# Queries of two heads made together on the two 64-row halves of TensorE

## The diff under test

For heads 2 to 15 the absorbed queries of both heads of a pair are made in one place, `queries_two(n + 1)`, between transpose groups 0 and 1 of the odd head n (1, 3, ..., 13). The three passes of the two heads alternate: rows 0 to 63 into `QO`, rows 64 to 127 into a bank of `T`. This takes a place in the order of the banks of `T` (`("qB", n + 2)`). The even heads 2 to 14 make no query any more. Heads 0 and 1 are as before.

```diff
@@ -91,7 +91,10 @@
         if n >= 1:
             t += [("P", n - 1, g) for g in (3, 4, 5, 2, 6)]
             qo += [("V", *x) for x in v_tickets(n - 1)[1]]
-        t += [("P", n, g) for g in (0, 1)]
+        t.append(("P", n, 0))
+        if n % 2 == 1 and n + 2 < H:
+            t.append(("qB", n + 2))
+        t.append(("P", n, 1))
         if n == 1:
             t.append(("wkT", 2))
         if n == 0:
@@ -101,7 +104,7 @@
         if n >= 2:
             qo.append(("o", n - 2))
         qo += [("V", *x) for x in v_tickets(n)[0]]
-        if n + 1 < H:
+        if n + 1 < H and (n == 0 or n % 2 == 1):
             qo.append(("qA", n + 1))
         if n % 2 == 0 and n // 2 + 1 < NP:
             qo.append(("qp", n // 2 + 1))
@@ -122,6 +125,11 @@
 
 
 T_AT, QO_AT, QO_SPLIT_AT, STAGED_AT = bank_order()
+
+
+def by_pairs(n):
+
+    return n >= 3 and n % 2 == 1
 
 
 def freed(key):
@@ -444,7 +452,7 @@
 
         pool.wait_ge(qo_full, max(QO_AT[("V", H // QH - 1, len(V_GROUPS) - 1)], QO_AT[("qp", NP - 1)]) + 1)
         split_expert(3)
-        pool.wait_ge(qo_full, QO_AT[("qA", H - 1)] + 1)
+        pool.wait_ge(t_full, T_AT[("qB", H - 1)] + 1)
         split_expert(4)
 
         pool.wait_ge(scores, 8 * H)
@@ -489,6 +497,10 @@
             else:
                 act.wait_ge(qa0_full, 1)
             act.activation(qT[:, n % 2, 0, :], bank[:, 0:SQ], ACT.Copy).then_inc(signal, 1)
+
+        def qB_hi(n):
+            bank = bank_of(("qB", n))
+            act.activation(qT[:, n % 2, 0, :], bank[:, 0:SQ], ACT.Copy).then_inc(t_hi, 1)
 
         def copy_v(q, g):
             t0, m = V_GROUPS[g]
@@ -587,8 +599,10 @@
             for ticket in v_tickets(n)[0]:
                 copy_v(*ticket)
             probs_hi(n, 0)
-            if n + 1 < H:
+            if n + 1 < H and not by_pairs(n + 1):
                 qA_hi(n + 1)
+            if n + 2 < H and by_pairs(n + 2):
+                qB_hi(n + 2)
             probs_hi(n, 1)
             exponential(n, 1, 0)
             if n == 0:
@@ -702,6 +716,10 @@
                 dve.wait_ge(qa0_hi, 1)
             dve.tensor_tensor(qT[:, n % 2, 1, :], bank[:, 0:SQ], qT[:, n % 2, 0, :].bitcast(F32), ALU.subtract).then_inc(signal, 1)
 
+        def qB_lo(n):
+            bank = bank_of(("qB", n))
+            dve.tensor_tensor(qT[:, n % 2, 1, :], bank[:, 0:SQ], qT[:, n % 2, 0, :].bitcast(F32), ALU.subtract).then_inc(t_free, 1)
+
         def first_values_lo(g):
             t0, m = V_GROUPS[g]
             n = KLAST if t0 == KT - 1 else P
@@ -860,9 +878,11 @@
             exp_shift(n, 1)
             if n == 0:
                 first_values_lo(2)
-            if n + 1 < H:
+            if n + 1 < H and not by_pairs(n + 1):
                 qA_lo(n + 1)
             probs_lo(n, 0)
+            if n + 2 < H and by_pairs(n + 2):
+                qB_lo(n + 2)
             probs_lo(n, 1)
             if n == 0:
                 first_values_lo(3)
@@ -1087,6 +1107,21 @@
             rows = slice(a * DH, (a + 1) * DH)
             split3(bank[:, 0:SQ], lambda s: wkT[rows, s, p, :], lambda m: qp[rows, m, :], ready=ready).then_inc(signal, 1)
 
+        def queries_two(n):
+
+            qo_for(("qA", n))
+            other = bank_for(("qB", n + 1))
+            p = n // 2
+            group = next(i for i, (j, m) in enumerate(WKT_GROUPS) if j <= p < j + m)
+            pe.wait_ge(t_free, T_AT[("wkT", group)] + 1)
+            pe.wait_ge(qo_free, freed(("qp", p)))
+            for i, (s, m) in enumerate(PASSES):
+                for a, bank in enumerate((QO, other)):
+                    rows = slice(a * DH, (a + 1) * DH)
+                    last = pe.matmul(bank[:, 0:SQ], wkT[rows, s, p, :], qp[rows, m, :], start=(i == 0), stop=(i == 2))
+                    if i == 2:
+                        last.then_inc((qo_full, t_full)[a], 1)
+
         def q_dot_bk(i):
 
             if i:
@@ -1138,7 +1173,9 @@
             u = 2 * n + qt
             ready = {}
             if qt == 0 and c == 0:
-                if n:
+                if by_pairs(n):
+                    pe.wait_ge(t_free, T_AT[("qB", n)] + 1)
+                elif n:
                     pe.wait_ge(qo_free, freed(("qA", n)))
                 else:
                     pe.wait_ge(qa0_hi, 1)
@@ -1268,8 +1305,10 @@
             score_chunk(n, 1, 2)
             score_chunk(n, 1, 3)
             transpose_probs(n, 0)
-            if n + 1 < H:
-                queries(n + 1)
+            if n == 0:
+                queries(1)
+            elif by_pairs(n + 2) and n + 2 < H:
+                queries_two(n + 1)
             transpose_probs(n, 1)
             if n == 0:
                 first_values(3)
```

## What the kernel has to compute

```python
q = einsum('bsd,dhf->bshf', layernorm(x), Wq) + bq
k = einsum('bsd,dhf->bshf', ctx, Wk) + bk
v = einsum('bsd,dhf->bshf', ctx, Wv) + bv
scores = einsum('bqhf,bkhf->bhqk', q / sqrt(64), k)
probs = softmax(scores, axis=-1)
x = x + tanh(g_xattn) * (einsum('bqhf,hfd->bqd', einsum('bhqk,bkhf->bqhf', probs, v), Wo) + bo)
x = x + tanh(g_ffn) * ffn(layernorm(x))
```

## Where the time went without the edit

| what | value |
|---|---|
| time, median of 3 runs | 268.38 us (268.08 to 269.88) |
| the profiled execution's own time | 268.7 us |
| its span on the slowest core | 266.9 us |
| TensorE matmul busy | 254.0 us, 95% |
| VectorE busy | 207.6 us, 78% |
| ScalarE busy | 175.0 us, 66% |
| granted TensorE clock, mean per core | 0.987 to 1.000 |
| TensorE's share of the chain that ended last | 81% |

### Its profile

How to read it: one execution, slowest core, us unless ns; L and a number is a source line. 1 busy time by engine, 2 the same in 40 slices (tenths; PEclk the granted TensorE clock), 3 DMA queues, 4 the chain that set the end, 5 groups by cost and what they waited for, 6 DMA issues and landing times.

```text
span 266.9 us, 5248 instructions; the slowest of 8 cores (262.7 to 266.9 us)
## 1 busy us (share of the span) xinstructions
PE 254.0 (95%) x1835; PEld 233.6 (88%) x1835; DVE 207.6 (78%) x520; ACT 175.0 (66%) x368; POOL 108.2 (41%) x118
## 2 busy tenths in 40 slices
PE   5799999999999999999999999999998999889995
PEld 4588789999999999999999999999986888889994
DVE  2357998878887988787879887878779799539975
ACT  2225776777677667776777777777775767446763
POOL 4179871333333545151518060615194427440000
PEclk9959999999999999999999999999999999999999
DMA  4696000000140020000000200000004020200000
GB/s 92 186 240 100 2 2 4 0 0 2 25 139 0 4 81 0 2 1 2 0 2 0 82 2 0 2 0 4 0 19 145 2 81 2 81 2 0 4 1 20
DMA packets 11657, 8.91 MB, mean 33 GB/s; under 512 B 1566, under 2 KB 11120, under 8 KB 11632
## 3 DMA queue, kind: packets, MB, share of 16 engines
q1 hardware_dynamic: 11312, 8.44, 12.3%
q10 hardware_dynamic: 320, 0.14, 0.2%
HBM read 8.45 MB, written 0.13 MB: 32 GB/s over the span
## 4 chain that ended last, share of the span: by engine, by line
PE 81%; DVE 7%; DMA 4%; ACT 3%; issue 1%; POOL 1%; SPq 1%; DVEq 0%; POOLq 0%
PE S L1039 25%; PE PV L1184 16%; PE T L1161 16%; PE QO L1039 9%; PE S L1320 4%; DMA ctx_raw<-in_ctx 4%; PE QO L1194 2%; DVE cmax L754 2%; PE T L1320 2%; PE PV L1352 2%; ACT probs L538 1%; DVE probsT L750 1%; PE QO L1352 1%; POOL w_over L413 1%; DVE dsum L772 1%
## 5 line engine op out<-in xcount | busy, mean ns | idle before, releaser
L1039 PE MATMUL S<-ctxT,qT 128*128 128x512 f32 (+2 forms) x384 | 90.5, 365 | 0.6 <-ACT probs L538 0.6
L524 ACT ACTIVATE probsT<-T 128x512 fp32r<-128x512 f32 x94 | 56.4, 601 | 44.2 <-PE T L1161 44.1
L754 DVE TENSOR_REDUCE cmax<-S 128x1 f32<-128x512 f32 (+2 forms) x128 | 70.2, 568 | 17.3 <-PE S L1039 15.7
L1039 PEld LDWEIGHTS S<-ctxT,qT 128*128 128x128 f32 x384 | 63.1, 194 | 7.2 <-ACT probs L538 0.8
L1161 PE MATMUL T<-ident,probs 128*128 128x128 f32 (+1 forms) x406 | 63.2, 275 | 2.2 <-DVE probsT L750 1.9
L425 POOL TENSOR_TENSOR vs<-vstage,ones 128x512 fp32r<-128x512 f32 (+1 forms) x24 | 23.2, 968 | 97.0 <-ACT vstage L500 97.0
L750 DVE TENSOR_TENSOR probsT<-T,probsT 128x512 fp32r<-128x512 f32 x94 | 62.3, 679 | 0.0
L538 ACT ACTIVATE probs<-S,shift 128x802 f32<-128x802 f32 x64 | 59.0, 929 | 0.5 <-DVE shift L768 0.2
L1184 PE MATMUL PV<-probsT,vs 128*128 128x256 f32 (+1 forms) x416 | 57.0, 284 | 0.1
L1161 PEld LDWEIGHTS T<-ident,probs 128*128 128x128 f32 (+1 forms) x406 | 48.5, 140 | 9.6 <-DVE probsT L750 2.6
L1184 PEld LDWEIGHTS PV<-probsT,vs 128*128 128x128 f32 (+1 forms) x416 | 51.4, 188 | 0.6 <-issue 0.3
(11 more groups left out here) (182 smaller groups left out, 308.9 us busy)
## 6 DMA issues: line engine op xcount, KB each, us to landing
w_raw<-in_L_ffn_routed_gate SPq DMA_DIRECT2D x7, 176.0 KB, 2.3
w_raw<-in_L_ffn_routed_up SPq DMA_DIRECT2D x7, 176.0 KB, 2.4
wo<-in_L_xattn_Wo SPq DMA_DIRECT2D x2, 512.0 KB, 11.9
w_raw<-in_L_ffn_routed_down SPq DMA_DIRECT2D x14, 64.0 KB, 2.2
ctx_raw<-in_ctx SPq DMA_DIRECT2D x3, 256.0 KB, 8.7
wq_raw<-in_L_xattn_Wq SPq DMA_DIRECT2D x1, 448.0 KB, 10.0
probs<-in_L_xattn_bk SPq DMA_DIRECT2D x1, 448.0 KB, 10.8
wk_raw<-in_L_xattn_Wk SPq DMA_DIRECT2D x1, 448.0 KB, 8.3
```

The source lines that it names most:

```text
L524: act.activation(probsT[:, n % 2, 0, kt:kt + 4, qt * P:(qt + 1) * P], bank.rearrange("p (m q) -> p m q", m=4), ACT.Copy).then_inc(signal, 1)
L754: dve.tensor_reduce(cmax[:, qt, c:c + 1], S[:, c, 0:CHUNKS[c][2]], AX.X, ALU.max).then_inc(chunk_max, 1)
L1039: last = pe.matmul(o, stationary(s), moving(m), start=start and i == 0, stop=stop and i == 2)
```

## On the chip

The changed kernel took 279.2 us (278.05 to 282.19, 4 runs) against 268.8 us (268.08 to 269.88, 4 runs): a ratio of 1.04, with a 95% interval of 1.031 to 1.049. It is slower by about 10.4 us. The profiled execution took 279.57 us, its slowest core 277.8 us from first to last instruction.

The account below looks back on a forecast made before the run. TensorE was taken to bound the kernel: seven pairs, each with 1.9 us of new wait less 0.54 us for a removed query group, add about 9.5 us to 268.4, giving 277.9; predicted 278.0 us, between 274.5 and 281.5.

Parts of the forecast that it names:

- TensorE bounds the loop and wins nothing back: Attention loop: TensorE, busy 95% of the span, issues in order and has no slack to win back a new wait.
- the seventh wait: Last of the seven pairs at the odd heads, counted like the others: 1.9 us of wait less 0.54 us.
- The two halves run side by side: Double query group at the odd heads: costs little more than a single one; if not side by side, up to 0.3 us more.
- The wait ends when VectorE has split the first group, and the transposes go on 1.9 us later than before: Odd heads: second transpose group needs the first's bank of T, so TensorE goes on at about 96.0, not 94.08.
- the 0.2 us by which the double group was to delay the copies: Odd heads: the double group ends some 0.1 to 0.3 us later, and so do the query's copies.
- A query group that is taken away gives back 0.54 us: Even heads 2 to 14: seven query groups lose their own place, each having held TensorE for 0.54 us.
- 9.5 us were forecast: Sum over the attention loop: seven pairs times (1.9 - 0.54) us, about 9.5 us added.

## Looking back

### Why the prediction was right, and where its terms were off

The forecast was slower, 278.0 us between 274.5 and 281.5; measured were 279.2 us. The main cause is the one it named: the second head's product takes a place in the order of the two banks of T, so the second group of transposes has to wait until VectorE has split the first. With the rest of the change kept and only this place taken away (product into the upper half of QO) the kernel took 268.7 us against 269.5 us before; with the kernel before and this wait alone it took 286.1 us. That the total came so near is partly luck: the waits alone were priced too high, and a loss by the clock, not in the forecast at all, filled the gap.

- *TensorE bounds the loop and wins nothing back.* Right inside the loop. With the wait alone, core 0 lost 1.75 us a pair there, as much as the waits moved the transposes (1.6 to 2.0 us). Wrong for the seventh wait, which the forecast counted like the others. At that place, behind head 14's query, the kernel before already waited 1.31 us for VectorE, and the new wait replaces that one. Where the clock stayed full (on two cores of a kernel that issues one head's three matmuls behind the other's and takes the same 279.3 us), the way from this query to the end took 69.7 us; before it took 69.9 us.
- *The two halves run side by side.* Right. The six matmuls start two by two, 0.01 us apart (at most 0.04 us in all 56 groups of the eight cores). The Trainium skill, TensorE: Matmul & The Clock Gate, Part 3, says that matmuls in different row groups run concurrently, about 4 ns apart; the trace agrees, with 4 ns as the median of the 168 pairs. The overlap bought nothing: TensorE then stood still for 1.5 to 1.6 us behind it.
- *The wait ends when VectorE has split the first group, and the transposes go on 1.9 us later than before* (at 96.0 in place of 94.08). Right in kind, 0.2 to 0.3 us too large: it was 1.69 us at four of the heads and 1.60 us at three. The queries of the group that was read began at 93.53 (and not at 93.75, where the view had cut off the first matmul), so 96.0 was 2.47 us behind them; measured were 2.23 and 2.15 us. What was too much is the 0.2 us by which the double group was to delay the copies: ScalarE's copy starts 0.66 us behind the double group and 0.65 us behind a single one. That VectorE's order sets the wait is shown: with the split of the probabilities moved ahead of the query's low part the transposes came 1.48 and 1.90 us behind the queries.
- *A query group that is taken away gives back 0.54 us.* Too small; without the group the even head went 0.69 us faster from its transposes to its weighted values. Together a pair cost 1.03 us over the loop and not 1.36 us. With the seventh at nothing, the change costs 6.0 us at full clock, where 9.5 us were forecast.
- *Nothing was said of the clock.* This step was missing. Behind some of the 1.6 us waits TensorE ran at 1.2 GHz for a few us. The one place measured costs 1.55 us, two in the loop 1.6 us each; where the clock fell behind head 14's query, the rest of the kernel took 2.2 us longer than with a full clock there; each core had one to three, where the kernel before had full clock from 30 to 210 us on all cores. On core 3, with three, they are all of the rest (11.4 us in all). The slowest core of the profiled execution had one, and lost 2.8 us more by a clock of 0.82 in the feed-forward part, whose cause is not shown. With VectorE's order changed in this way the waits were 0.87 and 1.28 us, and the kernel took 272.8 us, 6.4 us less; 3.2 us of them are the pairs' own length, and the stretches of lower clock behind 60 us were gone. That the waits bring the falls is shown: these vanish with the wait taken away, and come with the wait alone. Why they come behind some waits of a length and not behind others stays open.

So at full clock the forecast was 3.5 us too high (9.5 for 6.0 us), and the clock that it left out added some 4.4 us. The two errors nearly cancelled, and the total was nearer than its parts.

### What to carry to other kernels

A buffer that takes one more place in a rotation of two makes its neighbour wait for the buffer just filled: before looking at what the new work costs, find who now uses the bank of whom, and when the slowest reader lets go. If the reader is the engine with an ordered queue, the order in that queue sets the wait; here one exchanged line on VectorE was worth 6.4 us. Look for waits that are there already: a new one in the same place may cost nothing. Begin a timeline well ahead of what you read, since a view leaves out what ended before it, and a group can lose its first matmul. And price a wait on TensorE above its length, since its clock can fall behind it.

### What the runs showed of the hardware

- Matmuls on rows 0 to 63 and on rows 64 to 127 start together even if the program has all three of one half ahead of the other's: 124.40 and 124.41 us, the fourth matmul of the program beside the first. The Trainium skill, TensorE: Matmul & The Clock Gate, Part 3, says that matmuls start and end strictly in the order of the program. These records differ from it, and the measurement decides. The semaphore updates on completion agree with the records: in all 56 groups of that kernel the second product is complete 0.05 us behind the first. The kernel's time shows nothing of it.
- A wait of 1.6 us in the middle of a loop that is otherwise 95% busy was enough for the granted clock to fall at times from 2.4 to 1.2 GHz (0.94 over 30 us). On the eight cores of the changed kernel it fell 11 times between 30 and 250 us, each time in or right behind one of the 32 waits of 1.6 us and never at one of the 24 of 1.5 us. That is no rule: with the wait alone in the kernel before it also fell at waits of 1.53 us. With VectorE's order changed, waits of 0.87 and 1.28 us were followed by one fall, at 42 us on core 4.
- Where the second half's matmuls wait for the first half's to be complete, the six hold TensorE for 1.21 us, more than twice the 0.54 us of a group of three. Side by side, the last of the six starts 0.35 us behind the first.
